# Layer 1 of a two-layer graph network: a new order of the stages of a step, and 342 instead of 322 searched tiles

**Profiler page.** How to read it: one execution, slowest core, us unless ns; L and a number is a source line. 1 busy time by engine, 2 the same in 40 slices (tenths; PEclk the granted TensorE clock), 3 DMA queues, 4 the chain that set the end, 5 groups by cost and what they waited for, 6 DMA issues and landing times.

```text
span 3113.2 us, 107001 instructions
## 1 busy us (share of the span) xinstructions
PE 2980.0 (96%) x41366; PEld 2648.0 (85%) x41366; DVE 2628.6 (84%) x3885; ACT 1085.0 (35%) x2563; POOL 2298.0 (74%) x2421
## 2 busy tenths in 40 slices
PE   3999999999999999999799999999999999999998
PEld 3999999999999999999688888888788888888886
DVE  8777777878777777777689999899898999999986
ACT  2111111111111111111455555455455545555553
POOL 6777777777777777777477777777777777777774
PEclk9999999999999999999699999999999999999998
DMA  4111111111111111111233333333333333333332
GB/s 125 29 29 29 29 29 29 29 29 29 29 29 29 29 29 29 29 29 28 76 64 61 62 61 57 60 59 61 56 62 57 61 60 59 61 58 61 60 57 46
DMA packets 215841, 148.42 MB, mean 48 GB/s; under 512 B 120887, under 2 KB 196966, under 8 KB 215272
## 3 DMA queue, kind: packets, MB, share of 16 engines
q1 hardware_dynamic: 137992, 100.77, 13.4%
q0 software_dynamic: 77312, 40.51, 13.1%
HBM read 134.44 MB, written 8.22 MB: 46 GB/s over the span
## 4 chain that ended last, share of the span: by engine, by line
POOL 34%; issue 12%; PE 5%; DVE 1%; ACT 0%; DMA 0%; POOLq 0%; DVEq 0%; ACTq 0%
POOL xg L563 34%; PE ps L639 2%; PE ps L602 1%; PE ps L724 1%; PE ps L652 0%; PE ps L678 0%; DVE room L1103 0%; DMA xg<-h_table,idx 0%; PE ps L706 0%; PE ps L622 0%; DVE room L1018 0%; DVE row_var L977 0%; DVE room L1016 0%; DVE p_left L1014 0%; DVE blocks L1032 0%
## 5 line engine op out<-in xcount | busy, mean ns | idle before, releaser
L563 POOL DMA_INDIRECT xg<-h_table,idx x2414 | 2286.0, 947 | 779.5 <-issue 722.0
L639 PE MATMUL ps<-h,blocks 128*128 128x448 f32 x9968 | 2150.6, 372 | 67.5 <-DVE blocks L1032 62.5
L639 PEld LDWEIGHTS ps<-h,blocks 128*128 128x128 f32 x9968 | 1843.6, 189 | 276.4 <-issue 62.2
L1032 DVE TENSOR_TENSOR blocks<-scratch,ps 128x896 fp32r<-128x896 int16 x712 | 768.6, 1080 | 19.5 <-issue 13.9
L1103 DVE TENSOR_TENSOR room<-coef,ps 128x702 f32<-128x702 f32 (+1 forms) x522 | 606.7, 1204 | 5.2 <-issue 0.4
L907 ACT ACTIVATE p_left<-ps 78x128 f32<-78x128 f32 (+2 forms) x262 | 64.4, 246 | 1375.7 <-PE ps L665 1046.2
L1041 DVE SCALAR_TENSOR_TENSOR scratch<-ramp_sb,scratch,ps 128x448 f32<-128x448 f32 x712 | 481.3, 676 | 24.4 <-PE ps L639 16.0
L1046 DVE TENSOR_REDUCE xg<-scratch 128x32 f32<-128x448 f32 x712 | 441.6, 620 | 25.9
L724 PE MATMUL ps<-room,xg 128*32 128x52 f32 (+2 forms) x21882 | 391.3, 209 | 11.1 <-issue 5.7
L724 PEld LDWEIGHTS ps<-room,xg 128*32 128x32 f32 x21882 | 345.1, 109 | 29.6 <-issue 12.0
L1114 DVE TENSOR_TENSOR aggT<-aggT,ps 64x128 f32 (+1 forms) x262 | 74.1, 283 | 316.7 <-PE ps L703 268.1
(11 more groups left out here) (110 smaller groups left out, 1106.7 us busy)
## 6 DMA issues: line engine op xcount, KB each, us to landing
xg<-h_table,idx POOLq DMA_INDIRECT x2414
rows_b<-typ_short SPq DMA_DIRECT2D x130, 258.0 KB
scratch<-q_short SPq DMA_DIRECT2D x260, 96.0 KB
rows_b<-dst_short SPq DMA_DIRECT2D x130, 126.0 KB
coef<-in_edge_dram SPq DMA_DIRECT2D x130, 54.0 KB
att_tab<-p_table SPq DMA_DIRECT2D x393, 8.1 KB
p_table<-room SPq DMA_DIRECT2D x8, 297.0 KB, 3.7
X<-in_x_dram SPq DMA_DIRECT2D x7, 224.0 KB, 4.8
```

The lines of the kernel that those rows point to most:

```text
L563: pool.indirect_dma_start(xg[:, g.q, t - g.s * J, :], None, h_table[n], bass.IndirectOffsetOnAxis(ap=idx[:, t:t + 1], axis=0)).then_inc(L. ...
L639: last = pe.matmul(found_ps[b], blocks[:, b, c, :], h_2[:, a, c], start=(c == 0 and a == 0), stop=(c == NCH - 1 and a == 1))
L1032: dve.tensor_tensor(blocks[:, b], q_b[:, g.b, i, :].unsqueeze(1).broadcast_to([P, NCH, P]), block_ps.unsqueeze(2).broadcast_to([P, NCH, P] ...
```

**Starting point.**

| | before |
|---|---|
| median of 3 runs | 3119.96 us (3119.22 to 3120.47) |
| profiled execution | 3115.03 us, span 3113.2 us |
| busy over the span | PE 2980.0, DVE 2628.6, POOL 2298.0, ACT 1085.0 us |
| layer 1, 1700 to 2200 us | PE 485.01, DVE 458.43, POOL 378.10, ACT 260.00 us of 500 |
| layer 1, 2200 to 2700 us | PE 481.25, DVE 453.28, POOL 377.80, ACT 258.46 us of 500 |
| granted TensorE clock there | 1.00 |
| gathers / searched tiles, whole program | 2414 / 712 |

**Task.**

```python
# layer 1, h: normalized rows of x (12500 x 32); 200,000 edges (src, dst, etype)
x, y = h[src], h[dst]
c = w_comp[etype]                                       # E x 16
msg = einsum("eb,ebo->eo", c, einsum("ei,bio->ebo", x, weight))
x_hat = x @ A1_w.T + A1_b
y_hat = y @ A2_w.T + A2_b + rel_emb[etype]
a = tanh(relu(sum(x_hat * y_hat, -1) / sqrt(32)))       # one number an edge
nei = segment_sum(a[:, None] * msg, dst)
curr = h[src[last edge of each node]] @ self_loop_weight
x = x + relu(where(in_deg > 0, nei + curr, 0))
```

**Patch.** In layer 1 TensorE now searches all tiles of the new group in one run, then turns the quarters of the group three steps back, computes the attention rows, projects, and sums; placement and the turn fall one step later than before. VectorE writes the first two masks of the next group at the end of the preceding step, and the addition comes one step later, behind the scores, with its address loaded at the start of the step. ScalarE's order follows. The list of searched tiles goes from 2, 3, 2, 3 to 3, 3, 2 a step after the first eight, which makes 342 searched tiles for 322 and 20 gathers fewer. Layer 0 keeps its order.

```diff
--- before.py
+++ after.py
@@ -61,7 +61,7 @@
 MC = M // NCH
 TWELVE = 12
 LOOP = [1, FULL // TWELVE - 1]
-NP = [[3] * FULL, [2 if s < 8 else 3 if s == FULL - 1 else 3 - s % 2 for s in range(FULL)]]
+NP = [[3] * FULL, [2 if s < 8 or s % 3 == 1 else 3 for s in range(FULL)]]
 NPM = max(max(np) for np in NP)
 NS = FULL * NPM
 PS = NS // (2 * NPM)
@@ -168,12 +168,13 @@
         eng.wait_ge(sem, n)
 
 
-def over_steps(eng, k, body, lag, look):
+def over_steps(eng, k, body, lag, look, ahead=0):
 
 
     def step(i, r):
 
-        body([Group(i, r - d, k) if not isinstance(i, int) or 0 <= i * TWELVE + r - d < NG else None for d in range(lag + 1)])
+        body([Group(i, r - d, k) if not isinstance(i, int) or 0 <= i * TWELVE + r - d < NG else None
+              for d in range(-ahead, lag + 1)])
     for t in range(LOOP[0] * TWELVE):
         step(0, t)
     too_far = look(eng) if isinstance(k, int) else None
@@ -672,7 +673,7 @@
 
                     pe.wait_ge(L.G_set, g.order())
                     wait(pe, L.oT_set, g.order() - 1)
-                    wait(pe, L.added, g.order() - 1)
+                    wait(pe, L.o_set, g.order() - 1)
                     for c in range(cq):
                         rows, q = (P, c) if c < MQ else (F, 0)
                         last = pe.matmul(oT_ps[q * F:(q + 1) * F, 0:hh * w], weights[0:rows, c, :], G_sb[0:rows, c, 0:hh, 0:w],
@@ -684,7 +685,7 @@
                     hh, w = g.halves()
 
                     pe.wait_ge(L.oT_set, g.order())
-                    wait(pe, L.o_set, g.order() - 1)
+                    wait(pe, L.added, g.order() - 1)
                     pe.nop().then_inc(L.turn_go, 1)
                     for h in range(hh):
                         last = pe.matmul(o_ps[0:w, h, 0:no], oT_sb[:, h, 0:w], four_units[:], start=True, stop=True)
@@ -739,26 +740,24 @@
                         place_rows(gs[2])
 
                 def step_1(gs):
-                    tiles = gs[0].found_tiles(n) if gs[0] else []
-                    find_rows(tiles[0:1])
+                    find_rows(gs[0].found_tiles(n) if gs[0] else [])
+                    if gs[3]:
+                        sum_quarters(gs[3])
+                    if gs[0]:
+                        attention_rows(gs[0])
                     if gs[2]:
                         project_in_quarters(gs[2])
-                    find_rows(tiles[1:])
-                    if gs[2]:
-                        sum_quarters(gs[2])
-                    if gs[0]:
-                        attention_rows(gs[0])
                     if gs[1]:
-                        sum_edges(gs[1], gs[2])
-                    elif gs[2]:
-                        place_rows(gs[2])
+                        sum_edges(gs[1], gs[3])
+                    elif gs[3]:
+                        place_rows(gs[3])
 
                 def one_pass(k):
                     if not isinstance(k, int):
 
                         pe.wait_ge(L.recounted, k)
-                        return over_steps(pe, k, step_1 if n else step_0, 2, look_beyond)
-                    return all_steps(pe, step_1 if n else step_0, 2, look_beyond)
+                        return over_steps(pe, k, step_1 if n else step_0, 2 + n, look_beyond)
+                    return all_steps(pe, step_1 if n else step_0, 2 + n, look_beyond)
 
                 all_passes(pe, one_pass, None, lambda: pe.wait_ge(L.added, (PASSES + 1) * NG))
 
@@ -885,7 +884,7 @@
                     hh, w = g.halves()
 
                     act.wait_ge(L.summed, g.order())
-                    wait(act, L.turned, g.order() - 1)
+                    wait(act, L.projected if n else L.turned, g.order() - 1)
                     bank = G_ps[:, 0:hh, 0:cq * HW].rearrange("p h (c w) -> p h c w", c=cq)
                     to = G_sb[:, 0:cq, 0:hh, 0:w].rearrange("p c h w -> p h c w")
                     if n == 1:
@@ -897,6 +896,7 @@
                     hh, w = g.halves()
                     act.wait_ge(L.projected, g.order())
                     wait(act, L.turned, g.order() - 1)
+                    wait(act, L.placed, g.order() - 1)
                     act.activation(oT_sb[:, 0:hh, 0:w], oT_ps[:, 0:hh * w].rearrange("p (h w) -> p h w", h=hh),
                                    ACT.Copy).then_inc(L.oT_set, 1)
 
@@ -906,26 +906,33 @@
                     wait(act, L.placed, g.order() - 1)
                     act.activation(o_sb[0:w, 0:hh, 0:no], o_ps[0:w, 0:hh, 0:no], ACT.Copy).then_inc(L.o_set, 1)
 
-                def step(gs):
+                def step_0(gs):
                     if gs[2]:
                         copy_G(gs[2])
-                    if n == 1 and gs[0]:
-                        one_hots(gs[0])
-                    if n == 1 and gs[2]:
-                        copy_oT(gs[2])
-                    if n == 1 and gs[1]:
-                        attention(gs[1])
-                    if n == 1 and gs[0]:
-                        last_edges(gs[0])
                     if gs[1]:
                         placing(gs[1])
                     if gs[2]:
                         copy_o(gs[2])
 
+                def step_1(gs):
+                    if gs[3]:
+                        copy_oT(gs[3])
+                    if gs[2]:
+                        copy_G(gs[2])
+                    if gs[1]:
+                        attention(gs[1])
+                    if gs[0]:
+                        one_hots(gs[0])
+                        last_edges(gs[0])
+                    if gs[2]:
+                        placing(gs[2])
+                    if gs[3]:
+                        copy_o(gs[3])
+
                 def one_pass(k):
                     if not isinstance(k, int):
                         act.wait_ge(L.moved_on, k * (2 + 2 * n))
-                    return over_steps(act, k, step, 2, look_beyond)
+                    return over_steps(act, k, step_1 if n else step_0, 2 + n, look_beyond)
 
                 all_passes(act, one_pass)
 
@@ -1105,15 +1112,20 @@
                                           S_ps[:, js, :].unsqueeze(2).broadcast_to([P, k, C, WN]),
                                           ALU.mult).then_inc(L.Z_set, 2 if g.tail else 1)
 
-                def add(g):
-                    base = dve.value_load(bases[0:1, n, bass.ds(g.s, 1)], min_val=0, max_val=NPAD)
+                def window_of(g):
+
+                    return dve.value_load(bases[0:1, n, bass.ds(g.s, 1)], min_val=0, max_val=NPAD) if g else None
+
+                def add(g, base):
 
                     dve.wait_ge(L.placed, g.order())
+                    if n == 1 and not g.tail:
+                        dve.wait_ge(L.oT_set, g.order() + 1)
                     wait(dve, L.added, g.order() - 1)
                     window = aggT[OUT[n], bass.ds(base, P)]
                     dve.tensor_tensor(window, window, win_ps[OUT[n]], ALU.add).then_inc(L.added, 1)
 
-                def step(gs):
+                def step_0(gs):
                     new, old, back = gs[0], gs[1], gs[3]
                     tiles = new.found_tiles(n) if new else []
                     left = old.found_tiles(n)[1:] if old else []
@@ -1123,19 +1135,41 @@
                         if i < len(left):
                             pick_rows(old, left[i])
                         if i == 0 and back:
-                            add(back)
-                    if n == 1 and old:
-                        scores(old)
+                            add(back, window_of(back))
                     if old:
                         nodes(old)
                     for tile in tiles[0:1]:
                         pick_rows(new, tile)
                     for tile in tiles[2:]:
                         block_rows(new, tile)
-                    if n == 1 and old:
-                        coefficients(old)
                     if old:
                         spread(old)
+
+                def first_blocks(g):
+
+                    for tile in g.found_tiles(n)[0:2] if g else []:
+                        block_rows(g, tile)
+
+                def step_1(gs):
+                    following, new, old, back = gs[0], gs[1], gs[2], gs[5]
+                    tiles = new.found_tiles(n) if new else []
+                    base = window_of(back)
+                    if old:
+                        scores(old)
+                    if back:
+                        add(back, base)
+                    if old:
+                        nodes(old)
+                    for tile in tiles[0:1]:
+                        pick_rows(new, tile)
+                    for tile in tiles[2:]:
+                        block_rows(new, tile)
+                    if old:
+                        coefficients(old)
+                        spread(old)
+                    for tile in tiles[1:]:
+                        pick_rows(new, tile)
+                    first_blocks(following)
 
                 def restart():
 
@@ -1177,7 +1211,10 @@
                         dve.wait_ge(L.moved_on, k * (2 + 2 * n))
 
```

(5 more changed lines are left out.)

**Forecast.** The prediction took GpSimd's gathers in layer 1 as the bound, with TensorE close behind; ending about 23 us sooner, less about 5 us of new waits, gave 3119.96 - 18 = 3102 us, range 3090 to 3121 us.

**Effect.** The kernel now needs 1.6% more time.

The changed kernel takes 3170.43 us against 3119.95 us before, a ratio of 1.0158 (95% interval 1.0143 to 1.0174): slower by 50 us, where 18 us less was forecast. Its four runs lie between 3161.9 and 3174.28 us; the profiled one is the shortest, and the other three show a lower mean granted TensorE clock (0.980 to 0.982 of full speed against 0.984).

What follows compares the result with a forecast made beforehand.

Steps and rivals of the forecast that it cites:

- The step that failed: In layer 1, TensorE could end about 23 us sooner, about as GpSimd, with about 5 us lost in new waits.
- the old bound: In layer 1, GpSimd sets the time: 1042 gathers, 1.249 us each with issue, fill all 1300 us of the stretch.
- 5 us of new waits: In layer 1, new waits of the third mask and of the one-hot rows lose about 5 us of the 23 us.
- The sum for TensorE: In layer 1, 78 us freed on TensorE against 55 us spent, so it could end about 23 us sooner.
- twenty more searches: On TensorE in layer 1, twenty tiles moved from gather add searches of about 2.77 us each, 55 us.
- one switch less between search and projection: On TensorE in layer 1, one switch less a step gives 0.32 us, 42 us over 131 steps.
- the waits for masks: On TensorE in layer 1, two masks written a step ahead remove most of the 36 us of mask waits.
- as close behind: In layer 1, TensorE is close behind GpSimd's bound, idle mainly where a search waits for its mask.
- The rival: In layer 1, third-mask waits in 82 steps instead of 62 cost TensorE 48 us: 3145 us; chance of slower 0.13.

**Why the forecast of a faster kernel was wrong.**

**The main cause.** The changed kernel loses its time at the seven jumps back of the loops in which VectorE and ScalarE run layer 1, twelve steps to a turn. With both loops written out as straight code it took 3121.16 us, 1.0019 of the kernel before (3115.56 us on that chip), instead of 3170.43 us, 1.0158 (3119.95 us): 0.0139 of the time, some 43 us. Trace and run agree: twelve looped steps took 147.2 us and twelve written-out steps of the same launch 141.8 us, so seven jumps are 38 us of the profiled execution, which was the shortest of its four. At a jump VectorE stood still for 1.6 to 2.4 us, with nothing in the profile that it waited for. ScalarE stood for 8.3 to 9.1 us ahead of its first copy of a step, where it stands 2.0 to 2.5 us in the other steps, and VectorE's addition then waited for that copy. TensorE at last waited 2.5 to 3.3 us for a mask that VectorE wrote late. At four of the seven jumps its granted clock then fell from 1.00 to 0.50 (from 2.4 to 1.2 GHz), which cost 1.7 us each time and is part of the 38 us. With ScalarE's loop alone written out the kernel took 3147.69 us (1.0091) and TensorE's clock no longer fell: about half of the loss went with this loop, the rest when VectorE's was written out as well.

The Trainium skill, "Runtime: NRT & Kernel Launch", section Instruction fetch mechanics, says that a taken branch whose target is not in the sequencer's small window of instructions has to fetch it before it can go on. The traces fit this, but show no fetch ahead of a stall: the stalls come once in a turn of the loop and go with the loop, and the packets of one instruction queue fall from 237 to 191 when both loops are written out (from 201 to 190 in the kernel before).

**Why the kernel before did not pay.** The same jumps were there: VectorE stood still 0.9 to 1.9 us ahead of a mask at each. But GpSimd, whose gathers took all of the time and whose code has no loop, went on regardless; VectorE and TensorE made up for the stall in the next steps. With the loops written out the kernel before took 3119.92 us, a ratio of 0.9999.

**The step that failed.** The forecast read the old bound rightly (1042 gathers of 1.249 us fill 1300 us; the 9.5 gathers of a step are 11.87 us, where it wrote 11.8). Its failed step is the next one: it put the new time where the sums of steady work of the three engines meet, 23 us sooner, and its only term for time lost beside these sums was 5 us of new waits. It had no term for what the old bound had hidden: in the place of the 5 us the jumps took some 43 us. The sums themselves missed too. They promised 18 us less, and with the loops written out the kernel was still 6 us slower than before; the next two parts account for these 24 us, 11 by steps that gained less and 13 by a later start.

**The sum for TensorE.** The forecast charged TensorE 55 us for twenty more searches and gave it 78 us back, 42 us for one switch less between search and projection (0.32 us a step) and all 36 us of the waits for masks, so that it would end 23 us sooner, about 0.18 us a step. Without the jumps TensorE needed 10.06 us for a step of two searches and 12.50 us for one of three, 11.69 us on average with the mask waits all but gone (1.0 us in 1360), and the measured pace was 11.78 us against 11.85 us for the old steps (142.25/12). The gain was some 0.07 us a step and not 0.18 us. Nor did it come from the new order: with the old order kept and only the twenty tiles moved to search, TensorE worked without a wait where the code is straight, and twelve steps took 139.85 us, 11.65 us each. So the 42 us for switches were not there in the pace. The mask waits of that kernel were 6.6 us in place of 36.1 us, so most of them went without the new order too. What paid for the searches was room that TensorE had all along: in that straight code a step of two searches took 9.74 us and one of three 12.61 us, so the old list would have needed 11.17 us a step on TensorE (an estimate from these two), while GpSimd's gathers held the step at some 11.85 us. TensorE was not as close behind as the forecast had it.

**A term that was left out.** The addition, in which VectorE adds a group's result to the window of its nodes, comes one step later, and one more group is in flight. In the kernel before the first addition of layer 1 began at 1588.37 us and the last at 3095.00 us; with the loops written out at 1601.54 and 3101.06 us. The start costs 13.2 us, the steps give back 7.1 us; that is the 6 us by which even this version is slower. In the changed kernel itself the first addition begins 14.2 us later than before and the last 46.6 us.

**Two parts that do not add.** The order alone cost 0.3% (3124.22 us with the old list), the twenty searches alone 0.5% (3130.44 us in the old order; the kernel before took 3115.56 us beside both), the two together 1.6%. With the order alone GpSimd still has its old number of gathers, and its pace covers most of each jump. With the searches alone it has fewer, and twelve looped steps took 144.0 us against 139.85 us for straight ones, so the loops already show. With both, a turn of the loop costs 5.4 us more than straight steps.

**The rival.** The way to a slower kernel that the forecast named, the wait for the third mask growing to 48 us in every step and a time of 3145 us, was not what happened: the mask waits fell from 36.1 to 30.0 us, 20.1 us of these lay at the seven jumps, and with the jumps gone they were 1.0 us.

**Still open.** The old order with the new list and with the loops written out was not run. If its looped steps fell to the 139.85 us of its straight ones, seven turns would give back some 29 us of its 3130.44 us and leave it some 14 us below the kernel before; that is an estimate from these two numbers, and it would make the new order needless. Why ScalarE's stall is some 6 us beyond its usual wait, where VectorE's is about 2 us, is not settled. The loops brought 46 packets of the instruction queue with the new order and 11 with the old, which is a hint and no proof; where the loop's code lies in memory was not varied.

**What to carry to other kernels.**

When a change moves work off the engine that sets the pace, list what that engine's pace has been hiding: stalls at loop ends, waits of a microsecond, a late copy. Add them to the next engine's time, since they can come due once it has no slack. The same pace also stretches the waits of the other engines: a wait that it causes is no time to be earned by a new order. A period in the trace that is longer than its steady steps (here one step in twelve of 16 us among steps of 10 and 13) is the sign to look for, and two parts that each cost little alone are to be tried alone and together.

**What the runs showed of the hardware.**

At a loop's jump back VectorE stood for 1.6 to 2.4 us and ScalarE for 8.3 to 9.1 us, as idle time put down to "issue"; with straight code there was no such stall on VectorE, and ScalarE's longest wait of that kind was 2.5 us. Behind waits of 2.5 to 3.2 us TensorE's granted clock fell from 1.00 to 0.50 at four of seven jumps, and a search of 14 matmuls then took 4.4 to 4.7 us instead of 3.1 us. GpSimd was busy 76% of the stretch and yet set its pace, as each gather of 0.944 us was followed by 0.30 us of issue. The Trainium skill, "Perfetto Trace Analysis", section Identifying the Most-Contended Engine, calls the engine with the highest occupancy the most contended one, and for TensorE goes by MFU and the busy share of its weight loads. Here VectorE (about 91%) and TensorE's weight loads (83%) were busier than GpSimd, and writing out the loops of VectorE and ScalarE changed nothing in that kernel, so the measurement decides: for gathers the spacing of their starts is what to read.
